# A transformer block on one core: projections and attention as one program on shared tiles, with weight sums and ternary passes placed elsewhere

## What was changed

The programs of the projections and of attention become one block, so each engine goes from its part of the one to its part of the other with semaphores alone. Attention's tiles share memory with the first stage's: the exponentials lie in the raw weight buffers, the values and the turned sums in the scratch of the ternary passes, the attention result and the reloaded x in five raw buffers that move into a tile `home`; the projection banks are halves of attention's bank pairs. The weight sums, the ternary passes, the bounds and the splitting of the key weights take other places in the sequence of units. The fill of the key operands writes 32-bit pairs in two halves, and each part is stored with two transfers instead of three.

```diff
+        home = sb("home", [P, 5, CW], F32)
+        attn = home[:, 0:2, :].rearrange("p a c -> p (a c)").rearrange("p (t d) -> p t d", t=TT)
+        xr = home[:, 2:4, :].rearrange("p a c -> p (a c)").rearrange("p (t d) -> p t d", t=TT)
+        wo_sb = home[:, 4, :].rearrange("p (k d) -> p k d", k=KT)
...
-            raw = sb("raw", [P, RAW, CW], F32, ph)
+            raw = sb("raw", [P, 5, CW], F32, ph)
...
+            probs = raw[:, :, :].rearrange("p a c -> p (a c)").rearrange("p (r u a t) -> p r u a t", r=2, u=FS, a=2)
+            vals = above[:, :].bitcast(F32).rearrange("p (r t h e) -> p r t h e", r=2, t=LT, h=GH)
+            oT = junk[:, :].bitcast(F32).rearrange("p (r t) -> p r t", r=2)
...
+            proj = [pair_ps[i // 2][:, i % 2, :] for i in range(4)]
+            turned = [pair_ps[2][:, 0, :], pair_ps[2][:, 1, :], o_ps]
+            small_sums = misc[:, 0:CH]
...
+            def bank_of(kind, g, u):
+                return pair_ps[(place[kind, g, u] + BANKS - 1) % BANKS]
+            def wait_bank(pe, kind, g, u):
+                i = place[kind, g, u] - BANKS
+                if i == -BANKS:
+                    pe.wait_ge(s_xL, TT)
+                elif i < 0:
+                    pe.wait_ge(s_full, NQK - 2 * (-1 - i))
...
             def _(sp):
...
-                    for row, part in enumerate((0, 1, 0) if kind == "q" else (0, 0, 1)):
-                        dst = (q_parts if kind == "q" else k_parts)[8 * c:8 * c + 8, :, row, b * L:(b + 1) * L].rearrange("h d t -> (h d) t")
-                        sp.dma_start(dst, parts[:, i % PB, part, :]).then_inc(s_parts[i % PB], 16)
+                    one, both = (2, 0) if kind == "q" else (0, 1)
+                    dst = (q_parts if kind == "q" else k_parts)[8 * c:8 * c + 8, :, :, b * L:(b + 1) * L].rearrange("h d r t -> (h d) r t")
+                    sp.dma_start(dst[:, both:both + 2, :], parts[:, i % PB, :, :]).then_inc(s_parts[i % PB], 16)
+                    sp.dma_start(dst[:, one, :], parts[:, i % PB, 0, :]).then_inc(s_parts[i % PB], 16)
...
             def _(pool):
...
-                w_low(0, 0, KT).then_inc(s_wL, 1)
+                pool.wait_ge(s_xn, 2)
+                for k in range(KT):
+                    w_low(0, k)
...
                 for n in range(N):
                     if units[n][0] != "v":
+                        for k in range(KT):
+                            if n == LAST_V + 1 + max(k - 1, 0):
+                                w_low(1, k)
...
-                    if n == LAST_V:
-                        w_low(1, 0, 2)
-                    if n == LAST_V + 1:
-                        w_low(1, 2, KT).then_inc(s_wL, 1)
-                    if n == FIRST_K:
+                    if n in (FIRST_K, FIRST_K + 1):
...
-                        for s in range(SLOTS):
+                        for s in (2 * (n - FIRST_K), 2 * (n - FIRST_K) + 1):
                             for a in range(2):
-                                pool.memset(ks(s)[HALF * a + HALF // 2:HALF * (a + 1), :, :], SHIFT_UNIT).then_inc(a_kones, 1)
+                                pool.memset(operand_pairs[HALF * a + HALF // 2:HALF * (a + 1), s, 1, :, :],
+                                            SHIFT_UNIT_PAIR).then_inc(a_kones, 1)
...
             def _(pe):
...
-                    if n == 10:
+                    if n == 12:
                         square_sum(1)
-                    if n in (12, 15, 21):
+                    if n in (8, 14, 22):
...
+                        if u == 1 and 1 <= n <= NG:
+                            pe.wait_ge(s_thr, 3)
...
             def _(act):
...
                 square_sums(0)
+                abs_sum(0)
+                abs_sum(1)
+                abs_sum(2)
...
-                    if n == 6:
+                    if n in (6, 7, 8, 9):
+                        abs_sum(n - 3)
+                    if n == 10:
                         square_sums(1)
-                        abs_sum(0)
-                    if n == 7:
-                        for j in range(1, 8):
-                            abs_sum(j)
...
+                        abs_sum(7)
+                    if n == LAST_V:
                         w_high(1)
-                    if n in (13, 14, 15, 17):
+                    if n in (13, 15, 17, 19):
...
             def _(dve):
...
+                measure(2)
                 x_low(0)
-                measure(2)
...
                     if n == 0:
                         measure(6)
                         measure(7)
+                        bound_part(0)
...
                     if n == 2:
-                        normed(4)
-                        normed(5)
-                        bound_part(0)
+                        for t in range(LT, TT):
+                            normed(t)
...
                     if n == 9:
+                        threshold(0)
+                    if n in (9, 11, 13, 15):
+                        above_chunk((n - 9) // 2)
+                    if n in (10, 12, 14, 16):
+                        ternary((n - 10) // 2)
+                    if n == 11:
                         bound_part(1)
-                    if n == 11:
+                    if n == 13:
                         unit_of(1)
-                    if n == 13:
-                        threshold(0)
-                    if n in (13, 15, 17, 19):
-                        ternary((13, 15, 17, 19).index(n))
-                    if n == 16:
+                    if n == 15:
                         threshold(1)
-                    if n == 22:
+                    if n == 23:
                         threshold(2)
```

More of the change, by code:

```diff
@@ L212, in sandwich_block @@
                 of = "v" if kind == "v" else "qk"
-                place.append(count[of])
+                unit_place.append(count[of])
                 count[of] += 1
@@ new lines, in _ @@
+                for t in range(LT):
+                    load_x(t)
+                    sp.dma_start(raw[:, 0, t * D:(t + 1) * D], wvT[:, t, :]).then_inc(s_wv[t], 16)
+                load_raw("q")
+                sp.dma_start(bv_sb[:, :], bv).then_inc(s_small, 16)
+                sp.dma_start(bq_sb[:, :], bq).then_inc(s_small, 16)
+                sp.dma_start(bk_sb[:, :], bk).then_inc(s_small, 16)
+                sp.dma_start(gs_n[:, :], gate_s).then_inc(s_small, 16)
+                sp.dma_start(us_n[:, :], up_s).then_inc(s_small, 16)
@@ new lines, in _ @@
+                for t in range(LT, TT):
+                    load_x(t)
+                load_raw("k")
+                for j in range(7):
+                    load_raw(j)
+                sp.wait_ge(s_wvL, KT)
+                load_raw(7)
+                sp.wait_ge(s_wL, KT)
+                sp.wait_ge(s_sq, 1)
+                load_raw(8)
+                for n, (kind, c, b) in enumerate(units):
+                    if kind == "v":
+                        if n - LT in (LT, LT + 1, LT + 2):
+                            sp.wait_ge(s_asum, n - 3)
+                            load_raw(n + 1)
+                        continue
+                    i = unit_place[n]
+                    sp.wait_ge(s_low, i + 1)
+                    one, both = (2, 0) if kind == "q" else (0, 1)
+                    dst = (q_parts if kind == "q" else k_parts)[8 * c:8 * c + 8, :, :, b * L:(b + 1) * L].rearrange("h d r t -> (h d) r t")
+                    sp.dma_start(dst[:, both:both + 2, :], parts[:, i % PB, :, :]).then_inc(s_parts[i % PB], 16)
+                    sp.dma_start(dst[:, one, :], parts[:, i % PB, 0, :]).then_inc(s_parts[i % PB], 16)
+                    if n == FIRST_K + 2:
+                        sp.wait_ge(a_kones, SLOTS)
+                        sp.wait_ge(s_parts[0], 32 * 3)
+                        load_operands(sp, 0)
+                        load_operands(sp, 1)
@@ L687, in _ @@
+                for i in range(PB):
+                    sp.wait_ge(s_parts[i], 32 * len(range(i, NQK, PB)))
+                sp.wait_ge(a_kones, 2 * SLOTS)
                 for n in range(NG + 2):
@@ L705, in _ @@
             @block.gpsimd
             def _(pool):
-                pool.memset(vals[:, :, :, :, :], 1.0).then_inc(a_vones, 1)
+                pool.memset(identf[:, :], 0.0).then_inc(s_ident, 1)
+                pool.wait_ge(s_ident, 1)
+                pool.affine_select(out=identf[:, :], in_=identf[:, :], compare_op=ALU.not_equal, fill=1.0,
+                                   base=0, pattern=[[-1, P]], channel_multiplier=1).then_inc(s_ident, 1)
+                pool.memset(ones[:, :], 1.0).then_inc(s_ones, 1)
@@ new lines, in _ @@
+                pool.wait_ge(s_xn, 2)
+                for k in range(KT):
+                    w_low(0, k)
+                pool.memset(later_keys[:, :, :, :], 0.0).then_inc(s_mask, 1)
+                pool.memset(diag[:, :, :], 0.0).then_inc(s_mask, 1)
+                pool.wait_ge(s_mask, 2)
+                for a in range(2):
+                    half = slice(HALF * a, HALF * (a + 1))
+                    for e in range(2):
```

(186 more changed lines are left out.)

423 lines of the change are left out of this document (105 added, 318 removed).

## What the kernel has to compute

```python
def attn(x, Wq, bq, Wk, bk, Wv, bv, Wo, bo):          # h = 32, hd = 16
    q = (x @ Wq.T + bq).reshape(b, l, h, hd).transpose(0, 2, 1, 3)
    k = (x @ Wk.T + bk).reshape(b, l, h, hd).transpose(0, 2, 1, 3)
    v = (x @ Wv.T + bv).reshape(b, l, h, hd).transpose(0, 2, 1, 3)
    scores = jnp.einsum('bhqd,bhkd->bhqk', q, k) / math.sqrt(hd)
    scores = jnp.where(causal, scores, -jnp.inf)
    att = jax.nn.softmax(scores, axis=-1)
    out = jnp.einsum('bhqk,bhkd->bhqd', att, v)
    return out.transpose(0, 2, 1, 3).reshape(b, l, d) @ Wo.T + bo

def bitlinear(x, w, scale):
    thr = jnp.mean(jnp.abs(w)) * 0.7
    wq = jnp.sign(w) * (jnp.abs(w) > thr)
    return jnp.einsum('bsd,od->bso', x, wq * scale)

x = x + layernorm(attn(layernorm(x), ...))
h = layernorm(x)
hidden = silu(bitlinear(h, gate_w, gate_scale)) * bitlinear(h, up_w, up_scale)
x = x + layernorm(bitlinear(hidden, down_w, down_scale))
```

## Baseline

| | us |
|---|---|
| median of 3 runs (lowest, highest) | 502.72 (502.2, 503.39) |
| the profiled execution | 506.09 |
| its span | 504.4 |
| TensorE busy | 427.5 (85%) |
| VectorE busy | 301.6 (60%) |
| ScalarE busy | 224.7 (45%) |
| GpSimd busy | 168.5 (33%) |

### Its profile

One profiled execution on the slowest core, in us unless ns is written; L12 is line 12 of the kernel. 1 busy time (PEld: TensorE's weight loads), 2 busy tenths in 40 slices (PEclk: granted clock), 3 DMA queues, 4 the chain that ended last, 5 costly groups with the idle time before them and its releaser, 6 DMA issues. The chain is left out here.

```text
span 504.4 us, 7519 instructions
## 1 busy us (share of the span) xinstructions
PE 427.5 (85%) x2874; PEld 241.0 (48%) x2874; DVE 301.6 (60%) x536; ACT 224.7 (45%) x285; POOL 168.5 (33%) x176
## 2 busy tenths in 40 slices
PE   0688996944799999999887996989999999999990
PEld 0467885831243434344424442545555645555550
DVE  4854319924858787888701598776555375322236
ACT  3222896310267777777781345522222515222222
POOL 4600209761033333232332429399840100000000
PEclk9887997985569999999988997999999999999996
DMA  8992226254112121121056401223300002000002
GB/s 278 415 423 101 97 94 237 77 166 148 32 34 66 34 65 43 57 54 44 3 193 221 152 0 43 83 69 100 104 2 0 0 1 85 0 1 0 2 0 83
DMA packets 32980, 45.48 MB, mean 90 GB/s; under 512 B 4528, under 2 KB 25008, under 8 KB 31024
## 3 DMA queue, kind: packets, MB, share of 16 engines
q1 hardware_dynamic: 32512, 41.85, 24.9%
q10 hardware_dynamic: 432, 3.15, 1.6%
HBM read 36.46 MB, written 8.39 MB: 89 GB/s over the span
## 5 line engine op out<-in xcount | busy, mean ns | idle before, releaser
L860 DVE TENSOR_REDUCE mx<-pair 128x2 f32<-128x1024 f32 (+2 forms) x96 | 97.1, 1043 | 28.7 <-PE pair L759 28.5
L831 ACT ACTIVATE probs<-pair,scale_e 128x1024 f32<-128x1024 f32 x80 | 88.8, 1113 | 39.3 <-PE pair L773 39.2
L719 POOL TENSOR_SCALAR_AFFINE_SELECT probs<-probs 128x512 f32<-128x512 f32 x64 | 39.8, 634 | 99.0 <-ACT probs L831 99.0
L1063 PE MATMUL gate_ps<-x2T,gate_t 128*128 128x512 f16 x256 | 62.5, 388 | 1.9 <-ACT x2T L1098 1.9
L1274 DVE SCALAR_TENSOR_TENSOR hid<-up_ps,us_n,silu 128x512 f32<-128x512 f32 x32 | 24.0, 751 | 62.2 <-PE up_ps L1063 62.2
L1063 PE MATMUL up_ps<-x2T,up_t 128*128 128x512 f16 x256 | 60.8, 380 | 0.0
L1040 PE MATMUL down_ps<-w_sb,hidH 128*128 128x512 f32 x128 | 56.3, 440 | 2.9 <-DVE hidL L1277 2.9
L751 PE MATMUL pair<-w_sb 48*128 48x512 f16 (+3 forms) x256 | 38.0, 335 | 19.1 <-PEq L134 13.7
L395 PE MATMUL proj<-xT,w_sb 128*128 128x512 f32 x192 | 50.0, 421 | 3.8 <-POOL w_sb L302 3.8
L1040 PE MATMUL down_ps<-w_sb,hidL 128*128 128x512 f32 x128 | 51.0, 398 | 0.0
L795 PE MATMUL o_ps<-probs,vals 128*32 128x256 f32 (+2 forms) x640 | 49.5, 404 | 1.1 <-POOL probs L719 1.1
(11 more groups left out here) (118 smaller groups left out, 608.9 us busy)
## 6 DMA issues: line engine op xcount, KB each, us to landing
raw<-in_gateT SPq DMA_DIRECT2D x4, 1024.0 KB, 13.7
raw<-in_upT SPq DMA_DIRECT2D x4, 1024.0 KB, 21.7
u_raw<-in_upT SPq DMA_DIRECT2D x16, 256.0 KB, 3.4
d_raw<-in_downT SPq DMA_DIRECT2D x16, 256.0 KB, 2.8
q_parts<-parts SPq DMA_DIRECT2D x24, 128.0 KB, 1.8
raw<-in_downT ACTq DMA_DIRECT2D x3, 1024.0 KB, 7.0
k_parts<-parts SPq DMA_DIRECT2D x24, 128.0 KB, 1.9
w_sb<-q_parts SPq DMA_DIRECT2D x32, 96.0 KB, 2.6
```

Source lines behind the costliest of these rows:

```text
L719: pool.affine_select(out=tri, in_=tri, compare_op=ALU.is_ge, fill=0.0, base=0, pattern=[[0, GH], [1, P]], channel_multiplier=-1).then_inc( ...
L831: act.activation(probs[:, g % 2, u, :, :], bank_of("exp", g, u)[:, :, :], ACT.Exp, scale=scale_e[:, 0:1]).then_inc(a_exp, 1)
L860: dve.tensor_reduce(maxima[:, :, pairs[0]:pairs[-1] + 1, r], bank_of("max", n, u)[:, :, 0:len(pairs) * w].rearrange("p a (j t) -> p a j t" ...
L1063: mm = pe.matmul(banks[a][:, :], w[:, kt, bass.ds(ht * P, P)], x2T[:, part, kt, b * L:(b + 1) * L], start=kt == 0 and part == 0, stop=kt = ...
```

## Forecast, written ahead of the run

TensorE, in program order, was taken to bound the kernel between the first projections and attention. The terms 11 + 3.8 + 2 + 1 + 1.5 = 19.3 us led to a forecast of 483.5 us, range 477 to 491 us.

## On the chip

New time over old: 0.9532, so faster.

| | before | after |
|---|---|---|
| median, us (4 runs each) | 502.46 | 480.13 |
| lowest to highest | 501.47 to 503.39 | 479.68 to 480.62 |
| span of the profiled execution | 504.4 | 478.7 |

The ratio after to before is 0.9532, with a 95% interval of 0.9498 to 0.9566: 22.3 us less. The two profiled spans differ by more, 25.7 us, because the profiled execution of before took 506.09 us, 3.6 us over its median, and that of after 480.42 us, 0.3 us over its own.

A forecast was written before the change was run, and what follows sets the result against it.

The forecast's parts named there:

- The gap between projections and attention: TensorE's 13.70 us idle between last projection and first score matmul; removing the barrier gives 11 us, 2.5 us of waiting remaining.
- The start: Start of the kernel: the reordering there was estimated to give 1 us.
- The bound: TensorE's 4.07 us wait for the bound: 2 us counted as gain, since VectorE gives some back before normalising the second batch.
- The key weights' low half: TensorE's 3.81 us wait for the key weights' low half vanishes, as the subtractions are spread over three units.
- The clock in attention: Attention's start, at granted clock 0.54: a shorter idle stretch may raise it earlier, counted as 1.5 us.
- The way to slower: Second-batch waits for thresholds and ternary passes, plus clock 0.54 through more of attention, cost over 20 us: 506 us; slower 0.04.

## Review

### Why the prediction was right, and where its sum was not

The main cause of the 22.3 us is that TensorE is held less in the first stage; that the barrier went is the smaller part. In the two traces 15.5 us lie ahead of the end of the last projection and 10.2 us between that and attention's first shifted scores, the first matmuls that need the placed row maxima. The largest hold stood at the start, where VectorE's chain of small operations ran beside a subtraction on GpSimd. The old kernel with one added wait that keeps the two apart took 496.44 us against 504.45 us. With three more small edits (the bound of the query weights ahead of the second batch's normalisation, the fill as 32-bit pairs in two halves, two stores for each part instead of three) and still three programs and barriers it took 487.95 us against 503.46 us. So 15.5 us come without the merge, and 11.2 us of the difference in that run's trace lie ahead of the end of the last projection (95.32 instead of 106.56 us). The rest of the 22.3 us, some 7 us, belongs to the merge, the even spread of the key weights' low parts and the other reorderings together; no run separates these.

Point by point, each step of the sum first, then what the runs show:

- **The gap between projections and attention gives 11 us, as the barrier goes.** Right in size: 10.2 us. The barrier is somewhat over half of it. Holding TensorE for the landed stores again in the new program cost 3.2 us, the old 16-bit fill alone 3.3 us; both with the old three stores cost 7.6 us, and the 2.6 us still missing go with the block change, so 5.8 us for the barrier. From the other side, the old kernel with the four small edits has its barrier and 6.0 us more in this stretch than the new one. The other 4 us are the fill and the stores: those four edits alone brought the stretch of the old kernel from 27.7 to 23.6 us. The new program still waits 3.21 and 1.13 us there, more than the 2.5 us counted. ScalarE's last key conversion waits 4.47 us for a store, and on SyncE the stores stand behind eight operand loads issued from 84.95 to 88.7 us.
- **The start gives 1 us.** Mis-sized, and the largest error: to the end of the fourth unit the two traces differ by 7.7 us, and undoing only the collision in the old kernel moved that point by 6.7 us. About 4.5 us of that is the one operation (4.64 instead of 0.16 us), and 2.0 us the next unit (3.05 us at a granted clock of 1.00 instead of 5.03 us at 0.57). TensorE's wait of 3.89 us at 21.87 us named VectorE, but the prediction did not follow it back to the operation that held VectorE.
- **The bound gives 2 us.** Too small: with it back in its old place in the new kernel, the stretch from the fourth unit to the second batch's q units was 3.8 us longer. That is 4.1 us of wait and 1.6 us of slower unit (4.58 instead of 2.97 us), less what short waits gave back. The prediction counted no clock for it. Between before and after this stretch shrank by 5.2 us; 0.9 us of what is left over is the same unit, which took 5.47 us before.
- **The key weights' low half gives 3.8 us, as the wait vanishes.** Too large: from the start of the second batch's q units (66.54 us before, 53.69 us after) to the end of the last projection the change is 40.02 to 37.35 us, so 2.7 us. The wait of 3.81 us went, but a wait of 1.91 us at 64.16 us came ahead of the second threshold sum. Nor does the low half always come in time: in the four other profiled executions with the new order TensorE waited 1.07 to 1.10 us for it; in that of the kernel after it did not wait, while it ran the unit ahead at a granted clock of 0.53. With the wait for the stores put back, TensorE's row is:

```profile
68.04 19.38 PE L545 MATMUL pair<-xT,w_sb 128*128 128x512 f32 x84 [1.08 <-POOL w_sb L417]
```

- **The clock in attention gives 1.5 us.** Wrong: nothing in these two traces. The mechanism was that a shorter idle stretch lets the clock rise sooner. Windows of 8 us around the first shifted scores, before and then after, show it at the same level, and the whole stretch to the first turn of the attention result differs by 0.01 us. That so small a difference came out is in part chance, as this stretch took 133.7 to 136.5 us in the eight profiled executions, with the same number of matmuls. (Columns: window, length, TensorE, weight loads, VectorE, ScalarE, GpSimd, clock, DMA share, GB/s.)

```profile
126.29:134.29 8.00, 4.95 (x41) 2.04 (x41) 7.68 (x10) 0.27 (x1) 0.00 (x0) 0.50 0.01 1
134.29:142.29 8.00, 7.54 (x59) 3.20 (x59) 5.32 (x7) 5.67 (x6) 3.12 (x6) 0.50 0.21 57
142.29:150.29 8.00, 8.00 (x81) 2.79 (x81) 4.33 (x5) 4.79 (x6) 0.70 (x3) 0.63 0.16 44
```

```profile
100.61:108.61 8.00, 4.96 (x43) 2.06 (x43) 7.68 (x10) 0.27 (x1) 0.00 (x0) 0.50 0.12 32
108.61:116.61 8.00, 7.56 (x59) 3.20 (x59) 5.33 (x7) 5.67 (x6) 3.12 (x6) 0.50 0.20 60
116.61:124.61 8.00, 8.00 (x81) 2.81 (x81) 4.32 (x5) 4.81 (x6) 0.70 (x3) 0.63 0.14 42
```

  The first two groups have only score matmuls, paced by VectorE's maxima (7.68 of 8 us busy, TensorE 4.96). TensorE comes into that phase at 0.50 either way; before it had been idle for 13.70 us, and after it had waited 3.21 and 1.13 us.
- **The way to slower, thresholds and ternary passes that hold TensorE in the second batch.** It cost the wait of 1.91 us above and, in this trace, a low clock behind it (0.53 from 64.38 to 68.00 us), and the whole stretch still became 2.7 us shorter. The sum that TensorE waited with also needs the scale of the keys, which VectorE makes at 62.83 to 64.05 us, right behind a pass over a gate chunk.

The predicted time, 483.5 us, was 3.4 us over the measured 480.13 us. The sum of 19.3 us was short mainly by the start (6.7 us) and the bound; the terms for the gap (0.8 us), the key weights (1.1 us) and the clock (1.5 us) were too large and hid part of that. That the time came so near is in part luck: the direction and the gap were right, but the largest piece of the first stage was taken for almost nothing.

### To carry to other kernels

Before a gap is charged to a barrier, follow what stands behind the last thing it waits for: here a fill of 16-bit ones and a queue of operand loads and stores on SyncE, some 4 of 10 us. And follow each wait of the bounding engine at the start of a program back to one operation: an operation on a few columns that lasts microseconds is not its own cost. Here one wait on the other engine bought 8.0 us, about as much as the merged program and its reorderings add to four small edits (22.3 less 15.5 us).

### What the runs showed of the hardware

- A small VectorE operation with two tile inputs stalled for the whole of a GpSimd subtraction that ran beside it: 4.64 us beside 4.63 us in the kernel before, 0.16 us when one wait kept them apart, and in the kernel after 1.23 us at 6.29 us beside 1.26 us at 6.24 us. It also goes the other way: GpSimd's subtraction over 512 columns took 3.21 us at 73.52 us beside VectorE's ternary pass over 2048 columns (2.34 us from 73.36 us), and 1.16 us alone. GpSimd's fill was held too: the same four 32-bit fills took 2.24 us in the kernel after, with none of VectorE's passes over gate chunks beside them, and 3.31 and 3.22 us in the kernel with three programs and four small edits, with one such pair of passes beside each. The rows are of the kernel after (the first two) and of that with the four small edits.

```profile
73.36 2.34 DVE L784 SCALAR_TENSOR_TENSOR gate_t<-home,nthr,above 128x2048 f16<-128x2048 f32 x1
73.52 3.21 POOL L446 TENSOR_TENSOR parts<-full,parts 128x512 f16<-128x512 f32 x1 [0.66 <-DVE full L838]
81.00 3.31 POOL L346 MEMSET w_sb<- 32x512 f32 x4
```

- GpSimd's fill goes by elements and not by bytes: four fills of 32x512 32-bit elements took 2.24 us in the kernel after, eight of 32x1024 16-bit elements 7.94 us with the old fill put back, with the same bytes in each fill, so 0.56 us against 0.99 us.

```profile
76.85 2.24 POOL L454 MEMSET w_sb<- 32x512 f32 x4
```

  The Trainium skill (VectorE: DVE Perf Modes, "Zero memsets can be issued as uint32 (trn2)") says of VectorE that a memset takes the same time per element whatever the type; here GpSimd does nearly so, with a value that is not zero.
- Four units of 12 matmuls that came behind a wait of TensorE of 3.9 to 4.3 us took 4.6 to 5.5 us at a granted clock of 0.50 to 0.63, where the same units took 3.0 us at 1.00 without it; so 1.6 to 2.5 us came on top of such a wait. A shorter wait did so once: behind 1.91 us the clock was 0.53 in the kernel after, and behind 1.93 us at the same place it stayed at 1.00 with the wait for the stores put back.
